# Sampling two of nine deformable taps by dense bilinear weights, with 14 gathers a step instead of 18

## What was changed

Seven taps of each group are still gathered (14 gathers a step). The last two taps (8 units of image, group and tap for each 512 pixels, so that one unit falls on each step) are computed without gathers. For a unit, with hat(t) = max(0, 1 - |t|):

- TensorE spreads the unit's y position to 128 partitions, and ScalarE makes hat(py - y) for 8 tiles of source pixels: 8 `Abs` activations of 128x512 and 2 `Relu` activations of 128x2048 (`hats`, made for the step ahead).
- The x hats times the mask are made for four units at a time (`prepare_x`, `hat_x`, `prepare_mask`, `mask_hats`) and spread to 128 partitions for each unit (`spread_x`).
- VectorE multiplies the two in two multiplications of 128x2048 (`mix`); TensorE multiplies the transposed image by the result in 8 matmuls of 512 columns (`contract`, one step behind), ScalarE copies the sum out (`dense_values`), and one more matmul of 512 columns adds the tap to the output (`deform`, two steps behind).

Positions get their grid by one more matmul in the offset stage (`place`, `grid`). The seven stages of a pair are cut into twelve (halves of 512 pixels), one a step.

```diff
+NTAP = 7
+NDENSE = TAPS - NTAP
+GK = DG * NTAP
...
+    px, row = np.arange(PX), np.zeros((32, 1))
+    row[2] = 1.0
+    c["grid"] = row + (np.arange(32)[:, None] == 0) * (px // W)[None] + (np.arange(32)[:, None] == 1) * (px % W)[None]
+    c["place"] = np.zeros((32, 128))
+    for o in range(128):
+        if o % CH < 2 * DG * TAPS:
+            axis, tap = o % 2, o % CH // 2 % TAPS
+            c["place"][axis, o] = 1.0
+            c["place"][2, o] = (tap % 3 if axis else tap // 3) - 1
+    c["hat"] = -np.concatenate([4.0 * np.arange(TILES)[None] + (p // 32)[:, None], (p % 32)[:, None]], 1)
+    c["spread"] = (p[:, None] % 32 == p[None] % 32) * 1.0
     return {n: np.ascontiguousarray(a, dtype=np.float32) for n, a in c.items()}
 
...
-            STAGES = 7
-            RING = 4
...
+            STAGES = [(0, 0), (0, 1), (1, 0), (1, 1), (2, 0), (2, 1), (3, 0), (3, 1), (4, 0), (5, 0), (5, 1), (6, 0)]
+            RING, LAG = 4, 2
+            HATS = TILES // 2
...
+            HY = sb("HY", [128, 2, HATS, BANK])
+            M = [spare[:, 0:HATS * BANK].rearrange("p (c f) -> p c f", c=HATS), 
+                 RAW2[:, :, :, :].rearrange("p q c t -> p (q c t)")[:, 0:HATS * BANK].rearrange("p (c f) -> p c f", c=HATS)]
+            HX4 = spare[:, HATS * BANK:(HATS + 1) * BANK]
+            HXM, VD, zeros = sb("HXM", [128, 2, BANK]), [spare[:, (HATS + 1) * BANK:(HATS + 2) * BANK], sb("VD", [128, BANK])], spare[:, (HATS + 2) * BANK:(HATS + 2) * BANK + 128]
...
+            TB, WP, DB, MISC = PS[:, 0, :], PS[:, 0, GK * CG:GK * CG + GK * 4], PS[:, 1, :], PS[:, 2, :]
+            HXB, PYB, VB = PS[:, 3, :], PS[:, 4, :], PS[:, 5, :]
             NSTORE = 4 * 4 * HALVES * DG
             per_bank = 4 * HALVES
+            NT = NB * STEPS
+            BLOCK, LEAK, LAST, OUTER, FINAL = 10, 10, 11, 12, 12
...
-            def steps(engine, stage, weights, sample, finish, lag):
-
-                for s in range(STAGES):
-                    stage(engine, 0, s)
-                    if s < 2 and weights:
-                        weights(engine, s)
-                for th in range(NB * STEPS):
-                    sample(th)
-                    if th % per_bank == 0 and th:
-                        finish(th // per_bank - 1)
-                    b, s = th // STEPS, th % STEPS - lag
-                    if b + 1 < NB and s in range(STAGES):
-                        stage(engine, b + 1, s)
-                finish(NB * STEPS // per_bank - 1)
+            def startup(engine, stage, weights):
+                for i in range(len(STAGES)):
+                    stage(engine, 0, i)
+                    if i in (1, 3) and weights:
+                        weights(engine, i // 2)
+
+            def next_stage(engine, stage, th, lag):
+                b, i = th // STEPS, th % STEPS - lag
+                if b + 1 < NB and i in range(len(STAGES)):
+                    stage(engine, b + 1, i)
+
+            def due(n, after):
+
+                k = (n - after) // per_bank
+                return k if n >= after and n % per_bank == after % per_bank and k < NT // per_bank else None
+
+            def prepared(n):
+
+                g = {1: 2 * (n // 8) + 1, 5: 2 * (n // 8) + 2}.get(n % 8)
+                return g if g is not None and 4 * g < NT else None
+
+            def unit(th):
+
+                b, u = th // STEPS, th % STEPS
+                k, ti, e = u // 8, u // 4 % 2, u % 4
+                return b, k, ti, e // DG, e % DG
+
+            def channel(h, d, ti):
+                return 64 * h + 2 * (d * TAPS + NTAP + ti)
+
+            def column(ch, n):
+                return K["ident"][:, ch:ch + 1].broadcast_to([128, n])
 
...
+                    def mask_hats(g):
+
+                        v.wait_ge(s4_ps, g + 1)
+                        v.tensor_tensor(HXM[:, g % 2, :], HX4, MISC, ALU.mult)
+                        v.drain().then_inc(hxm, 1)
+
...
+                    def mix(th):
+
+                        v.wait_ge(hx_ps, th + 1)
+                        for part in range(2):
+                            v.wait_ge(hy, 2 * th + part + 1)
+                            if th:
+                                v.wait_ge(added, 2 * th + part - 1)
+                            v.tensor_tensor(M[part][:, :, :], HY[:, part],
+                                            HXB.unsqueeze(1).broadcast_to([128, HATS, BANK]), ALU.mult)
+                            v.drain().then_inc(mixed, 1)
 
...
-                    steps(v, stage_dve, None, sample, finish, 1)
+                    startup(v, stage_dve, None)
...
+                    for n in range(NT + FINAL - per_bank + 1):
+                        if n < NT:
+                            sample(n)
+                            if n and prepared(n - 1) is not None:
+                                mask_hats(prepared(n - 1))
+                            next_stage(v, stage_dve, n, 1)
+                            mix(n)
+                        if due(n, LEAK) is not None:
+                            leak(due(n, LEAK))
+                        if due(n, FINAL) is not None:
+                            finish(due(n, FINAL))
 
...
                 def _(t):
-                    def sample(th):
-                        tl, h, k = th // 2, th % 2, th // per_bank
+                    def prepare_x(g):
+
+                        b, k, ti, _, _ = unit(4 * g)
+                        if g:
+                            t.wait_ge(hxm, g)
+                        if g >= 4 and g % 2 == 0:
+                            t.wait_ge(e_sb, g // 2 - 1)
+                        for e in range(4):
+                            mm = t.matmul(MISC[32 * e:32 * e + 32, :], column(channel(e // DG, e % DG, ti) + 1, 32),
+                                          half(OFF[:, b % 2], k), start=True, stop=True)
+                        mm.then_inc(x4_ps, 1)
+
+                    def prepare_mask(g):
+
+                        b, k, ti, _, _ = unit(4 * g)
+                        t.wait_ge(sig, b + 1)
+                        t.wait_ge(x4, g + 1)
+                        for e in range(4):
+                            ch = 64 * (e // DG) + 2 * DG * TAPS + (e % DG) * TAPS + NTAP + ti
+                            mm = t.matmul(MISC[32 * e:32 * e + 32, :], column(ch, 32), half(SIG[:, b % 2], k),
+                                          start=True, stop=True)
+                        mm.then_inc(s4_ps, 1)
+
+                    def spread_y(th):
+
+                        b, k, ti, h, d = unit(th)
+                        if th:
+                            t.wait_ge(hy, 2 * th)
+                        t.matmul(PYB, column(channel(h, d, ti), 128), half(OFF[:, b % 2], k),
+                                 start=True, stop=True).then_inc(py_ps, 1)
+
+                    def spread_x(th):
+
+                        e = th % 4
+                        t.wait_ge(hxm, th // 4 + 1)
+                        if th:
+                            t.wait_ge(mixed, 2 * th)
+                        t.matmul(HXB, GR["spread"][32 * e:32 * e + 32, :], HXM[32 * e:32 * e + 32, th // 4 % 2, :],
+                                 start=True, stop=True).then_inc(hx_ps, 1)
+
+                    def turn_values(th):
                         t.wait_ge(val, th + 1)
-                        if th >= 2:
-                            t.wait_ge(t_sb, th - 1)
                         flat = VAL[:, th % 2, :, :].rearrange("p k c -> p (k c)")
-                        for c in range(5):
+                        for c in range(4):
                             n = min(128, GK * CG - 128 * c)
-                            o = 128 * c if c < 4 else 128 * (th % 2)
-                            mm = t.transpose(PS[0:n, th % 2 if c < 4 else 2, o:o + 128],
-                                             flat[:, 128 * c:128 * c + n], K["ident"][:, :])
+                            mm = t.transpose(PS[0:n, 0, 128 * c:128 * c + 128], flat[:, 128 * c:128 * c + n],
+                                             K["ident"][:, :])
                         mm.then_inc(t_ps, 1)
+
+                    def deform(th):
+
+                        tl, h = th // 2, th % 2
                         t.wait_ge(t_sb, th + 1)
-                        if th % per_bank == 0 and k >= 2:
-                            t.wait_ge(e_sb, k - 1)
-                        for c in range(5):
+                        for c in range(4):
                             n = min(128, GK * CG - 128 * c)
-                            mm = t.matmul(PS[64 * h:64 * h + 64, 3 + k % 2, 128 * (tl % 4):128 * (tl % 4) + 128],
-                                          DC[0:n, c, :], VT[0:n, th % 2, c, :], start=(c == 0), stop=(c == 4))
+                            t.matmul(PS[64 * h:64 * h + 64, 1, 128 * (tl % 4):128 * (tl % 4) + 128],
+                                     DC[0:n, c, :], VT[0:n, th % (LAG + 1), c, :], start=False, stop=False,
+                                     skip_group_check=True)
```

(167 more changed lines are left out.)

199 lines of the change are left out of this document (106 added, 93 removed).

## The computation

```python
h = relu(bn(conv2d(x, rb_w1) + rb_b1, rb_bn1))
h = bn(conv2d(h, rb_w2) + rb_b2, rb_bn2)
h = relu(h + x)
off_out = conv2d(h, off_w) + off_b                 # 36 offsets and 18 mask logits for each pixel
o, mask = off_out[:, :36], sigmoid(off_out[:, 36:])
py, px = o_y + iy + ky, o_x + ix + kx              # for each of 2 groups and 9 taps
# val = sum of the four corners of (py, px), weights (1-fy)(1-fx), (1-fy)fx, fy(1-fx), fy*fx, zero outside
g = val * mask
h = einsum('odck,bdckhw->bohw', dc_w, g) + dc_b
h = leaky_relu(bn(h, bn1), 0.1)
h = leaky_relu(bn(conv2d(h, cv2_w, pad=0), bn2), 0.1)
out = x + h
```

## Where the time went without the edit

| what | before |
|---|---|
| measured time, median of 3 | 4335.33 us |
| profiled execution, its time / its span | 4331.55 us / 4329.7 us |
| PE busy | 2974.0 us (69%) |
| DVE busy | 2952.6 us (68%) |
| ACT busy | 2244.2 us (52%) |
| POOL busy | 1155.8 us (27%) |
| POOL in the chain that ended last | 25% of the span (L1920) |
| waits of DVE for gathered data (L1972) | 870.4 us |
| wait of the first gather for the table | 102.0 us |

### Its profile

The page is one execution under the profiler, slowest core; times in us unless marked ns, Lnnn a source line. Parts: engine busy times, 40 slices in busy tenths (PEclk is TensorE's granted clock), DMA queues, the critical chain, the costliest instruction groups (busy, mean ns, idle before and its releaser), DMA issues. The chain is left out here.

```text
span 4329.7 us, 54326 instructions
## 1 busy us (share of the span) xinstructions
PE 2974.0 (69%) x20679; PEld 1303.4 (30%) x20679; DVE 2952.6 (68%) x3460; ACT 2244.2 (52%) x1945; POOL 1155.8 (27%) x1229
## 2 busy tenths in 40 slices
PE   3777549999999998999999999746117315511111
PEld 2555424233333333333333433323113212211111
DVE  5999857999999995799999999423324433333322
ACT  1444324999999995799999999100000000000000
POOL 2000000000000000000000000047777777777775
PEclk7565578999999999999999999877557556755555
DMA  2200000000000000000000000022211312311111
GB/s 43 94 1 1 1 3 1 1 2 1 1 1 2 1 2 1 1 2 1 1 1 1 2 2 1 14 49 66 59 53 57 72 53 57 72 52 57 53 53 47
DMA packets 125705, 106.28 MB, mean 25 GB/s; under 512 B 100432, under 2 KB 102608, under 8 KB 125436
## 3 DMA queue, kind: packets, MB, share of 16 engines
q0 software_dynamic: 36864, 75.57, 6.1%
q1 hardware_dynamic: 86940, 26.43, 2.8%
q10 hardware_dynamic: 1632, 0.56, 0.1%
HBM read 82.50 MB, written 19.96 MB: 24 GB/s over the span
## 5 line engine op out<-in xcount | busy, mean ns | idle before, releaser
L1551 ACT ACTIVATE adder_layer_Z<-adder_layer_CP,AN 128x2048 f32 x984 | 1873.7, 2007 | 33.5 <-PE PS L1512 32.7
L1512 PE MATMUL PS<-adder_layer_Z,c_adder_out 128*32 128x512 f32 x16896 | 1845.0, 593 | 58.3 <-ACT adder_layer_Z L1551 33.5
L1597 DVE TENSOR_SCALAR adder_layer_Z<-adder_layer_CP,AW 128x2048 f32 x1128 | 1370.0, 1282 | 45.7 <-PE PS L1512 31.7
L1920 POOL DMA_INDIRECT sampler_G<-neighbours,sampler_IDX x1152 | 1095.5, 951 | 452.7 <-issue 350.8
L1512 PEld LDWEIGHTS PS<-adder_layer_Z,c_adder_out 128*32 128x32 f32 x16896 | 653.4, 110 | 1249.6 <-issue 1172.5
L1972 DVE TENSOR_TENSOR sampler_G<-sampler_G,PS 128x2304 f32<-128x2304 f32 x64 | 163.5, 2555 | 871.0 <-DMA sampler_G<-neighbours,sampler_IDX 870.4
L2030 PE MATMUL PS<-c_ident,sampler_VAL 128*128 128x128 f32 (+1 forms) x320 | 79.7, 410 | 933.0 <-DVEq L1978 933.0
L2056 ACT ACTIVATE sampler_VT<-PS 128x512 f32<-128x512 f32 x64 | 38.2, 597 | 1314.5 <-PE PS L2030 1314.5
L1604 DVE SCALAR_TENSOR_TENSOR adder_layer_Z<-adder_layer_CP,AW,adder_layer_Z 128x1024 f32<-128x1024 f32 x384 | 476.4, 1282 | 35.6 <-issue 35.6
L2030 PEld LDWEIGHTS PS<-c_ident,sampler_VAL 128*128 128x128 f32 (+1 forms) x320 | 53.0, 198 | 967.4 <-DVEq L1978 966.2
L1469 POOL MEMSET XP<- 128x4624 f32 x1 | 4.0, 3951 | 1046.8 <-PE PS L1528 1046.8
(11 more groups left out here) (342 smaller groups left out, 1957.3 us busy)
## 6 DMA issues: line engine op xcount, KB each, us to landing
sampler_G<-neighbours,sampler_IDX POOLq DMA_INDIRECT x1152, 2.5
neighbours<-top_k_zero SPq DMA_DIRECT2D x16, 578.0 KB, 7.2
neighbours<-sampler_HT SPq DMA_DIRECT2D x256, 32.0 KB, 1.7
X<-in_x SPq DMA_DIRECT2D x8, 256.0 KB, 6.4
out<-X SPq DMA_DIRECT2D x8, 256.0 KB, 3.1
P<-in_L_conv_conv_w SPq DMA_DIRECT2D x4, 144.0 KB
P<-in_L_conv_add_w SPq DMA_DIRECT2D x4, 144.0 KB
RAW<-in_L_conv_w SPq DMA_DIRECT2D x4, 144.0 KB
```

The source lines that it names most:

```text
L1512: mm = t.matmul(PS[32 * j:32 * j + 32, k, :], K["adder_out"][:, 32 * i:32 * i + 32], Z[:, r % SLOTS, j, c:c + BANK], start=False, stop=Fal ...
L1551: op = a.activation(z(r, j), seen(ch, ty, tx), ACT.Relu, bias=ANf[:, weight(ty, tx, j, i)])
L1597: op = v.tensor_scalar(z(r, j), seen(ch, ty, taps[0]), AWf[:, weight(ty, taps[0], j, i)], 0.0, ALU.subtract, ALU.max)
L1920: g.indirect_dma_start(G[th % RING][:, k, :], None, tables[b], bass.IndirectOffsetOnAxis(ap=IDX[:, b % 2, step, k:k + 1], axis=0))\
```

## A guess before measuring

GpSimd's gathers were taken to set the sampler's pace, with the added work under 17.6 us a step. 4335 - 321 (gathers) + 10 (loop) + 10 (end) = 4034 us; it predicted 4032 us, between 4008 and 4100 us.

## Timing with the edit

Run time went down by 7.4%.

The changed kernel takes 4013.35 us (median of 8 runs, 4007.79 to 4014.96) against 4334.56 us, a ratio of 0.9257 with a 95% interval of 0.9247 to 0.9267. The profiled executions have spans of 4006.0 us and 4329.7 us; the one of the changed kernel took 4007.76 us, 5.6 us less than the median. In all rows PE is TensorE, PEld its weight loads, DVE VectorE, ACT ScalarE, POOL GpSimd.

A forecast was written before the change was run, and what follows sets the result against it.

The forecast's parts named there:

- four gathers less a step are 321 us, all on the path: Sampler's GpSimd gathers: 4 x 64 x 1.256 = 321 us saved, if no other engine needs over 17.6 us a step.
- the loop of the other engines is 14 to 18 us a step: Sampler's loop through VectorE, TensorE and ScalarE: 28 to 36 us spanning two steps, so 14 to 18 us a step.
- The prediction's loop: Sample, transpose, contraction, copy and stage, half convolution, spread, hats, second multiplication: 28 to 36 us over two steps.
- A matmul of 512 columns in float32: On TensorE: one comes every 0.86 us at the lower clock and every 0.43 us at the higher.
- Nine matmuls of a half stage: Half convolution on TensorE, in the sampler's loop: 3.9 to 7.7 us.
- The contraction's eight matmuls: TensorE's contraction in the sampler's loop: 3.4 to 6.9 us.
- the one matmul of the spread: TensorE's spread in the sampler's loop: 0.4 to 0.9 us.
- 10 us for steps in which the loop touches the gathers: Sampler steps holding a stage, at the lower clock: loop touches 17.6 us, buffers absorb some; 10 us allowed.
- one behind the other, 25.8 us a step: Sampler work serial at the lower clock: 205 us more over 64 steps, about 4550 us; chance of slower 0.04.
- about 10 were expected: Behind the last gather, to the block's eviction: two multiplications, contraction and extra copy add about 10 us to 13 us.
- hardly moves: Start of the sampler: claimed to hardly move, with no term in the sum.

## Review

### Why the prediction was right, and by how little

**The main cause.** The sampler's pace was and is GpSimd's gathers, 1.25 us each. The changed kernel issues 896 in place of 1152, and the stretch from the start of the first to the end of the last fell from 1446.2 to 1123.7 us. These 322.5 us are all but 1.2 us of the difference between the two profiled spans (323.7 us); the medians fell by 321 us, from 4334.6 to 4013.4 us. With nothing but the four gathers left out of the kernel before, it took 4016.5 us. The dense work had no price of its own in the time, because it stayed under the gathers.

**The step "four gathers less a step are 321 us, all on the path" held.** The price of one gather, 1.256 us, was read with its issue time and not from the 0.951 us of busy time alone; with the latter the sum would be 243 us. It did not change (950 ns and 0.305 us) though VectorE's busy share from 2860 to 3880 us rose from 35% (358.88 of 1020 us) to 64% (648.18 us).

**The step "the loop of the other engines is 14 to 18 us a step" gave the right number, by a path that is not the one that binds in plain steps, and with two terms mis-sized.** With four more gathers left out of the changed kernel (10 a step), where the gathers cannot be the pace, the loop showed itself: 14.0 us a step in the pair without stages and 16.8 to 17.0 us in the pairs with them. The gathers need 17.5. So half a microsecond a step lies between them in three of the four pairs, and with two gathers less (12) the kernel gained 79 us and not 160.

The prediction's loop went through the hats and one contraction and took two steps. In the last pair, without stages, the chain that ended last holds no hats at all: it goes in one step through VectorE's multiplication and reduction (5.3 us), the transposes (1.1), the contraction of the step before (1.9) and the two dense multiplications (4.6), or from those multiplications through TensorE's deformable matmuls and the next contraction back to them. The buffer that the multiplications write is free only when the contraction of the step before is done, and that contraction stands behind the transposes in TensorE's list. With stages the chain does pass through the convolutions (21% of it) and the hats (15%). The terms:

- A matmul of 512 columns in float32 was priced at 0.43 us at the higher clock and 0.86 us at the lower. That is the distance of two records, and one matmul has two: the 18 matmuls of a whole convolution stand in the kernel before as 36 records (first fence, with weight loads 0.85 us and then 0.43 us apart). Nine matmuls of a half stage stand as 18 records and take 8 us at the higher clock, not 3.9 (second fence, from the kernel with 10 gathers):

```profile
3303.99 18.51 PE L1721 MATMUL PS<-XP,WB 128*128 128x512 f32 x36 [0.49 <-DVEq L1804]
...
3305.86 0.34 PEld L1721 LDWEIGHTS PS<-XP,WB 128*128 128x128 f32 x1 [0.52 <-issue]
...
3306.71 0.34 PEld L1721 LDWEIGHTS PS<-XP,WB 128*128 128x128 f32 x1 [0.52 <-issue]
...
3310.75 0.19 PEld L1721 LDWEIGHTS PS<-XP,WB 128*128 128x128 f32 x1 [0.24 <-issue]
3311.18 0.19 PEld L1721 LDWEIGHTS PS<-XP,WB 128*128 128x128 f32 x1 [0.24 <-issue]
```

```profile
3438.60 7.99 PE L1745 MATMUL PS<-XP,W 128*128 128x512 f32 x18
```

- The contraction's eight matmuls should then have cost 6.9 us at the higher clock. They write to four different groups of 32 partitions, and four of them take the time of one: the two groups of four (8 records each) start 0.89 us apart at 3990.66 and 3991.55 us, where the granted clock is 1.00, and 1.71 us apart at 3984.35 and 3986.06 us, where it is 0.50. The term was 3.4 to 6.9 us and is 1.8 to 3.4.

The first error left out 4 to 8 us of the half convolution, the second put 1.6 to 3.5 us too much on the contraction, so they cancel only in part: with both put right (and the one matmul of the spread at two records) the prediction's own loop is 31 to 41 us, 15.5 to 20.5 us a step. That 14 to 18 us fitted the measured steps is luck in good part.

**The step "10 us for steps in which the loop touches the gathers" was too cautious: it cost nothing.** VectorE does fall behind. In the changed kernel its step lasts 30.0, 29.5 and 27.4 us when a pair's indices are due, and it starts up to 15.2 us behind the end of its step's last gather. It waits for ScalarE there, which has the hats (L2262 is the last of them) before the copy (L1805) that VectorE needs:

```profile
3364.89 3.22 DVE L2036 TENSOR_REDUCE sampler_VAL<-sampler_G 128x448 f32<-128x1792 f32 x1
...
3372.66 1.91 ACT L2262 ACTIVATE sampler_HY<-sampler_HY 128x2048 f32<-128x2048 f32 x1
...
3376.49 1.02 ACT L1805 ACTIVATE sampler_T<-PS 128x1024 f32<-128x1024 f32 x1
3377.57 0.46 DVE L1852 TENSOR_SCALAR sampler_pos<-sampler_T 128x224 f32<-128x224 f32 x2 [9.46 <-ACTq L1806]
...
3385.75 2.29 DVE L2063 TENSOR_TENSOR P<-sampler_HY,PS 128x2048 f32<-128x2048 f32 x1 [0.22 <-issue]
```

Then steps of 13 to 16.5 us catch up, and the gathers, which may run ahead by as many steps as there are buffers, never see it. With two buffers in place of four GpSimd waited for VectorE for 2.2 us in all. That kernel took 17 us more, though; seven waits of 2.0 to 2.7 us at every eighth step make up most of it, and what ends them is not known.

**The rival "one behind the other, 25.8 us a step" did not come, and the order of the work is why.** With the hats made in the step that uses them, the same instructions took 4231.5 us, 218 us more: VectorE then waited 284 us for hats, and its steps took 19.2 us in the last pair and 21.5 us before. A third of the gain was left.

**The ends.** The time from the last gather to the block's eviction grew by 7.3 us, from 13.1 to 20.4 us (about 10 were expected), that to the end of the kernel by 6.4 us, and the start of the sampler got 5.1 us shorter, where "hardly moves" was said. The stages cut into halves, whose evictions run beside the other half's matmuls, may be the reason for those 5 us; that is not shown, they were not tried alone. The part ahead of the sampler ended between 2750.5 and 2757.3 us in the traced executions of the kernels here without having been changed, so a few microseconds of any of these times say nothing. The forecast of 4032 us was 19 us too high; more than half of that is the 10 us allowed for the loop, the rest lies in the ends.

### What to carry to other kernels

When one engine issues many small transfers, its step is count times (busy + issue). Here moving some of them to idle engines gave their whole price back, and it can do so only until the loop through those engines is as long. Compute that loop over the in-order lists, with its look-ahead, and test it by taking more of the bound away: here two further gathers less gave half of their price, four less only a quarter. Buffers let the gathers run past single long steps of the others (27 to 30 us here); they did not help where the average was longer (the hats made in the step that uses them, 21.5 us, four buffers).

### What the runs showed of the hardware

- Four float32 matmuls with 32 output partitions each, into different groups of 32, take the time of one (0.89 us for four at granted clock 1.00, which is 2.4 GHz, 1.71 us at 0.50, which is 1.2 GHz). The Trainium skill, "TensorE: Matmul & The Clock Gate", section "The mechanism", says that 32x32 tiles of the array can hold different weights, compute different output slices and overlap in time. The trace agrees.
- The mean granted clock was higher in the stretches in which TensorE was busier: 0.82 from 2860 to 3880 us (753.6 of 1020 us busy) against 0.63 in the same stretch of the kernel before (393.9 us busy), and 0.74 in the last pair of the changed kernel, which has no stages (169.9 of 270 us busy).
- GpSimd is busy 0.94 us with a gather beside VectorE's multiplications with an operand in PSUM and beside its reductions, and at times 1.0 to 1.4 us beside operations with all their operands in SBUF: beside scalar operations (first fence) and beside additions of two tensors, of which each of the seven gathers that met one (L2053) took 1.06 to 1.38 us (second fence):

```profile
3381.59 0.39 DVE L1866 TENSOR_SCALAR sampler_above<-sampler_pos 128x448 f32<-128x448 f32 x1
3381.64 1.15 POOL L1973 DMA_INDIRECT sampler_G<-neighbours,sampler_IDX  x1 [0.30 <-issue]
...
3387.02 0.94 POOL L1973 DMA_INDIRECT sampler_G<-neighbours,sampler_IDX  x1 [0.31 <-issue]
```

```profile
3520.02 0.69 DVE L2053 TENSOR_TENSOR X<-X,sampler_U 128x512 f32<-128x512 f32 x1
...
3520.26 1.27 POOL L1973 DMA_INDIRECT sampler_G<-neighbours,sampler_IDX  x1 [0.30 <-issue]
```

The Trainium skill, "SBUF — State Buffer", section "Who interferes with whom", says that VectorE's copies, casts and scalar operations can take a port pair that is shared with GpSimd, and that an operation of VectorE with two inputs in SBUF contends with a GpSimd instruction that reads SBUF. The trace agrees: all gathers over 1.0 us but the first met such an operation. The sum is small, about 5 us over 896 gathers (850.9 us busy against 896 times 0.944).
